# A graph network kernel: adjacency transposed by DMA in byte pairs, longer neighbour sums, feature sum on ScalarE

**Profiler page.** One profiled execution on the slowest core, in us unless ns is written; L12 is line 12 of the kernel. 1 busy time (PEld: TensorE's weight loads), 2 busy tenths in 40 slices (PEclk: granted clock), 3 DMA queues, 4 the chain that ended last, 5 costly groups with the idle time before them and its releaser, 6 DMA issues. The chain is left out here.

```text
span 2662.5 us, 50930 instructions
## 1 busy us (share of the span) xinstructions
PE 2424.6 (91%) x19027; PEld 1509.6 (57%) x19027; DVE 1979.7 (74%) x2584; ACT 646.4 (24%) x1414; POOL 411.7 (15%) x420
## 2 busy tenths in 40 slices
PE   7198886999999999896999999999999589999998
PEld 3154444999999998642333333333333244478886
DVE  3289997889999999997999999999999811212132
ACT  0277761012222222306000000021111311133332
POOL 0022225123333343500000000000000211000000
PEclk9599998999999999998999999999999899999999
DMA  4665550100111010220010001111211164202122
GB/s 115 196 202 197 201 157 22 29 24 30 34 32 36 28 35 30 81 63 28 21 34 21 27 21 33 36 45 56 63 57 30 59 217 150 77 29 88 48 75 75
DMA packets 100650, 186.41 MB, mean 70 GB/s; under 512 B 39029, under 2 KB 40109, under 8 KB 99625
## 3 DMA queue, kind: packets, MB, share of 16 engines
q1 hardware_dynamic: 73561, 150.44, 17.6%
q10 hardware_dynamic: 22800, 20.45, 2.3%
q0 software_dynamic: 4160, 13.63, 1.4%
HBM read 136.63 MB, written 47.88 MB: 69 GB/s over the span
## 5 line engine op out<-in xcount | busy, mean ns | idle before, releaser
L1309 PE MATMUL a_acc<-a_wgt,hbuf 128*32 128x416 f32 x9984 | 873.4, 513 | 8.9 <-DVE a_wgt L1265 8.9
L1265 DVE SCALAR_TENSOR_TENSOR a_wgt<-a_rho_b,f_qj,adjT 128x1664 f32<-128x1664 f32 x416 | 800.1, 1944 | 39.3 <-DMA a_rho_b<-rho 4.4
L1048 PE MATMUL a_acc<-hbuf,a_wgt 128*128 (+1 forms) x5408 | 627.7, 277 | 36.6 <-DVE a_wgt L1018 36.2
L1018 DVE SCALAR_TENSOR_TENSOR a_wgt<-a_rho_b,a_qj,adjT 128x512 f32<-128x512 f32 (+1 forms) x728 | 607.5, 875 | 55.4 <-PE a_acc L1048 16.8
L1309 PEld LDWEIGHTS a_acc<-a_wgt,hbuf 128*32 128x32 f32 x9984 | 337.3, 110 | 544.7 <-issue 544.4
L1048 PEld LDWEIGHTS a_acc<-hbuf,a_wgt 128*128 128x128 f32 x5408 | 612.3, 192 | 52.2 <-issue 48.5
L1620 PE MATMUL l_acc<-l_parts,l_cols 128*128 (+1 forms) x1352 | 308.4, 390 | 5.1 <-ACT l_cols L1603 2.9
L1620 PEld LDWEIGHTS l_acc<-l_parts,l_cols 128*128 128x128 f32 x1352 | 253.3, 188 | 60.6 <-issue 5.2
L1653 DVE SCALAR_TENSOR_TENSOR l_zres<-l_acc,l_rdeg,l_zres 128x512 f32<-128x512 f32 x26 | 19.5, 751 | 219.6 <-PEq L1626 205.4
L1603 ACT CAST l_cols<-adjT 128x512 fp32r (+3 forms) x182 | 107.1, 590 | 202.6 <-PE l_acc L1620 201.5
L1321 POOL TENSOR_TENSOR a_rstd<-a_var,a_mhalf 128x1 f32<-128x1 f32 x13 | 24.5, 1887 | 831.5 <-ACT a_var L1363 831.5
(11 more groups left out here) (180 smaller groups left out, 1716.4 us busy)
## 6 DMA issues: line engine op xcount, KB each, us to landing
l_rows<-in_adj_dram SPq DMA_DIRECT2D x25, 832.0 KB
l_rows<-in_adj_dram SPq DMA_DIRECT2D x25, 831.5 KB
a_rho_b<-rho SPq DMA_DIRECT2D x16, 832.0 KB, 4.2
x<-l_x POOLq DMA_DIRECT2D x26, 256.0 KB, 2.7
a_xin<-x ACTq DMA_DIRECT2D x26, 256.0 KB, 2.7
x<-a_xin ACTq DMA_DIRECT2D x26, 256.0 KB, 2.0
p_xin<-x SPq DMA_DIRECT2D x26, 256.0 KB, 2.7
l_xin<-x SPq DMA_DIRECT2D x26, 256.0 KB, 2.7
```

The lines of the kernel that those rows point to most:

```text
L1018: nc.vector.scalar_tensor_tensor(out=wgt[b][:, 0:w], in0=rho_b[head % 2][:, 0:w], scalar=A.qj[:, bass.ds(j, 1), head], in1=adjT[:, bass.ds ...
L1048: last = nc.tensor.matmul(bank[m][:, (i - i0) * (d + 1):(i - i0 + 1) * (d + 1)], wgt[b][:, i * P:(i + 1) * P], h[:, bass.ds(j, 1), head, : ...
L1265: nc.vector.scalar_tensor_tensor(out=wgt[:, n % W, :], in0=rho_b[u % 2][:], scalar=F.qj[:, j, head:head + 1], in1=adjT[:, j, half * FD:(ha ...
L1309: last = nc.tensor.matmul(acc[u % 2][k][32 * g:32 * g + 32, :].rearrange("p (t c) -> p t c", c=32), weights[k], streams[:, :, 32 * g:32 * ...
```

**Timings so far.**

| | before |
|---|---|
| median of 3 runs (lowest, highest) | 2672.5 us (2665.63, 2674.12) |
| the profiled execution's own time, its span | 2664.24 us, 2662.5 us |
| TensorE busy, share of the span | 2424.6 us, 91% |
| VectorE busy | 1979.7 us, 74% |
| ScalarE busy | 646.4 us, 24% |
| GpSimd busy | 411.7 us, 15% |
| mean granted TensorE clock (1 is full) | 0.968 |
| DMA queue 1: MB, share of the 16 engines' span | 150.44 MB, 17.6% |

**Reference program.**

```python
# layer 0
s = adj @ x[:, 0];  s = where(sum(adj, 1) > 0, s, 0)
x = layernorm(x + relu(x @ w_self.T + s[:, None] * sum(w_neigh, 1)))
# layer 1: 4 heads of 128
h = (x @ W) by heads;  e = leaky_relu(h.a1[i] + h.a2[j], 0.2), masked where adj[i, j] == 0
x = layernorm(x + elu(softmax_j(e) @ h))
# layer 2: 8 heads of 64, softmax of e[i, j, h] over axis 1 (j), masked in the same way
x = layernorm(x + softmax_j(e) @ g)
# layer 3
agg = (adj > 0) @ x / max(deg, 1)
x = layernorm(x + relu(concat(x @ W_self + b_self, agg @ W_nb + b_nb) @ W_comb + b_comb))
```

**Patch.** Nodes are dealt out so that each pair of tiles holds 256 consecutive nodes, the even ones in one tile and the odd ones in the other. ScalarE writes the converted rows as bytes, 3328 to a row; one DMA a tile, issued by ScalarE's queue, transposes them as 1664 two-byte elements into `adjT`, whose layout is now [node pair, tile pair, row, parity], so a reader of one tile steps over every second byte. TensorE's transposes and ScalarE's copies of them are gone. The neighbour sum runs over a whole half in one instruction instead of two; the head scores of layer 0 are two products and one reduction instead of eight products that accumulate. The sum of the layer's output over nodes, for nodes without neighbours, comes from ScalarE's copy of the transposed features (four pieces that accumulate) and not from GpSimd's additions. The first column of x is laid over the partitions by 26 small matmuls instead of a DMA through memory. In the first attention, head 0 is scaled by VectorE and the others by ScalarE instead of GpSimd, and its chunks are of 4, 4, 4, 4, 4, 3, 3 tiles. All hardware loops are written out (that part of the diff is left out here).

```diff
-CH = [(0, 7), (7, 6), (13, 7), (20, 6)]
+SIZE1 = [4, 4, 4, 4, 4, 3, 3]
+AT1 = [sum(SIZE1[:c]) for c in range(len(SIZE1))]
...
+def nodes(a, t, lo=0, hi=P):
+
+    n0 = 2 * P * (t // 2) + t % 2
+    return a[n0 + 2 * lo:min(n0 + 2 * hi - 1, N):2]
...
-                    sp.dma_start(scr["x0"][t0:t0 + n], w["x"][t0:t0 + n, 0:1].rearrange("a b -> (a b)")).then_inc(x0_stored, 16)
             first.load(sp)
...
-            sp.wait_ge(x0_stored, 2 * 16)
-            sp.dma_start(first.x0row[:, 0:N], scr["x0"][0:N].partition_broadcast(P)).then_inc(first.x0_in, 16)
...
+        @block.scalar
+        def _(act):
+            tail = (T - 1) * P
+            x0_in = w["x"][0:tail, 0:1].rearrange("(t p) a -> p (t a)", p=P)
+            with nc.allow_non_contiguous_dma("the first column of x, a row of it to a partition"):
+                act.dma_start(x0col[:, 0:T - 1], x0_in).then_inc(x0col_in, 16)
+                act.wait_ge(x0col_zero, 1)
+                for lo, hi in ((0, SPLIT), (SPLIT, TAIL)):
+                    act.dma_start(x0col[lo:hi, T - 1:T], w["x"][tail + lo:tail + hi, 0:1]).then_inc(x0col_in, 16)
+            for c in range(NCH):
+                w0 = chunk_tiles(c) * P
+                act.wait_ge(x0_done, c + 1)
+                nc.scalar.copy(first.x0row[:, c * CW:c * CW + w0], px0[c % 2][:, 0:w0]).then_inc(first.x0_in, 1)
...
+            def x0_rows():
+                pe.wait_ge(x0col_in, 3 * 16)
+                for c in range(NCH):
+                    if c >= 2:
+                        pe.wait_ge(first.x0_in, c - 1)
+                    for i in range(chunk_tiles(c)):
+                        t = c * CT + i
+                        last = nc.tensor.matmul(px0[c % 2][:, i * P:(i + 1) * P], x0col[:, t:t + 1].to_broadcast([P, P]),
+                                                ident[:], start=True, stop=True)
+                    last.then_inc(x0_done, 1)
...
-        rows_bf = [sb(f"rows_bf{i}", [P, HALF], BF16) for i in range(2)]
-        identb = sb("identb", [P, P], BF16)
+        rows8 = [sb(f"rows8_{i}", [P, NP], U8) for i in range(2)]
...
+        cols16 = adjT[:].rearrange("p b i two -> p b (i two)").bitcast(U16)
...
-                pool.wait_ge(h_ready, t + 1)
-                pool.wait_ge(hsum_done, t + 1)
-                nc.gpsimd.tensor_tensor(hsum[:].rearrange("p (h d) -> p h d", d=d), h[:, t, :, 0:d],
-                                        hsum[:].rearrange("p (h d) -> p h d", d=d), ALU.add).then_inc(hsum_done, 1)
...
-            def columns(t, hf):
-
-                pe.wait_ge(conv_done, 2 * t + hf + 1)
-                for c in (2 * hf, 2 * hf + 1):
-                    if c >= 2 or not (isinstance(t, int) and t == 0):
-                        pe.wait_ge(cols_ready, 4 * t + c - 1)
-                    for i in range(CH[c][1]):
-                        o = (CH[c][0] + i) * P - hf * HALF
-                        last = nc.tensor.transpose(tp[c % 2][:, i * P:(i + 1) * P],
-                                                   rows_bf[hf][:, o:o + P], identb[:])
-                    last.then_inc(tp_done, 1)
...
-            pe.wait_ge(hsum_done, T + 1)
-            nc.tensor.matmul(p_y[:], ones[:], hsum[:], start=True, stop=True).then_inc(hmean_done, 1)
+            skewed(body)
+
+            pe.wait_ge(xsum_ready, 1)
+            for k in range(K):
+                last = nc.tensor.matmul(p_y[:], xsum[:, k:k + 1].to_broadcast([P, P]), w1[:, k, :],
+                                        start=(k == 0), stop=(k == K - 1))
+            last.then_inc(hmean_done, 1)
...
-                    act.wait_ge(tp_done, 4 * (t - 1) + 2 * (hf + 1))
-                elif hf == 0:
+                if warm(t):
+                    act.wait_ge(cols_in[b], 8 * (t - b))
+                elif t == 0 and hf == 0:
                     act.wait_ge(pads_zero, 1)
                 if hf == 0 and warm(t):
                     act.wait_ge(s_ready, t - 1)
-                nc.scalar.activation(rows_bf[hf][:], rows[hf][:], ACT.Copy,
+                nc.scalar.activation(rows8[b][:, hf * HALF:(hf + 1) * HALF], rows[hf][:], ACT.Copy,
                                      accum_out=deg2[b][:, hf:hf + 1]).then_inc(conv_done, 1)
...
-                if isinstance(t, int) and t == 0 and hf == 0:
+            def columns(t, b):
+                if t == 0:
                     act.wait_ge(first.folds_stored, 4 * 16)
-                for c in (2 * hf, 2 * hf + 1):
-                    act.wait_ge(tp_done, 4 * t + c + 1)
-                    j0, n = CH[c]
-                    nc.scalar.copy(adjT[:, j0:j0 + n, bass.ds(t * P, P)],
-                                   tp[c % 2][:, 0:n * P].rearrange("p (n c) -> p n c", c=P)).then_inc(cols_ready, 1)
+                act.dma_start_transpose(cols16[:, :, t * P:(t + 1) * P], rows8[b][:].bitcast(U16)).then_inc(cols_in[b], 16)
...
-                nc.scalar.copy(x1T[:].rearrange("p k c -> p (k c)"), p_x1[:]).then_inc(x1T_ready, 1)
+                for k in range(K):
+                    last = nc.scalar.activation(x1T[:, k, :], p_x1[:, k * P:(k + 1) * P], ACT.Copy,
+                                                accum_out=xs[:, k, t:t + 1])
+                last.then_inc(x1T_ready, 1)
...
-                for k in range(2):
-                    if k == 1:
-                        dve.wait_ge(sum_done, 4 * t + 2 * hf + 1)
-                    nc.vector.scalar_tensor_tensor(
-                        out=prod[:, 0:HALF // 2], in0=rows[hf][:, k * HALF // 2:(k + 1) * HALF // 2], scalar=1.0,
-                        in1=x0row[:, (2 * hf + k) * HALF // 2:(2 * hf + k + 1) * HALF // 2],
-                        op0=ALU.mult, op1=ALU.mult, accum_out=s4[b][:, 2 * hf + k:2 * hf + k + 1]).then_inc(sum_done, 1)
-                dve.wait_ge(sum_done, 4 * t + 2 * hf + 2)
+                    dve.wait_ge(x0_in, NCH)
+                if t > 0 or hf > 0:
+                    dve.wait_ge(sum_done, 2 * t + hf)
+                nc.vector.scalar_tensor_tensor(
+                    out=prod[:, 0:HALF], in0=rows[hf][:], scalar=1.0, in1=x0row[:, hf * HALF:(hf + 1) * HALF],
+                    op0=ALU.mult, op1=ALU.mult, accum_out=s2[b][:, hf:hf + 1]).then_inc(sum_done, 1)
+                dve.wait_ge(sum_done, 2 * t + hf + 1)
...
-                for k in range(2 * H):
-                    last = nc.vector.scalar_tensor_tensor(
-                        out=prod[:, k * d:(k + 1) * d], in0=h[:, t, k % H, 0:d], scalar=1.0,
-                        in1=avec[:, k // H * d:(k // H + 1) * d], op0=ALU.mult, op1=ALU.mult,
-                        accum_out=scores[:, bass.ds(t, 1), k])
-                last.then_inc(score_done, 1)
+                for k in range(2):
+                    nc.vector.tensor_tensor(prod[:, k * D:(k + 1) * D].rearrange("p (h d) -> p h d", d=d), h[:, t, :, 0:d],
+                                            avec[:, k * d:(k + 1) * d].unsqueeze(1).to_broadcast([P, H, d]),
+                                            ALU.mult).then_inc(prods_ready, 1)
+                dve.wait_ge(prods_ready, 2 * t + 2)
+                nc.vector.reduce_sum(scores[:, t, 0:2 * H], prod[:, 0:2 * D].rearrange("p (h d) -> p h d", d=d),
+                                     AX.X).then_inc(score_done, 1)
...
+                if j == T - 1:
+                    dve.wait_ge(x1T_ready, T)
+                    nc.vector.reduce_sum(xsum[:], xs[:], AX.X).then_inc(xsum_ready, 1)
...
-        def scale(t, b):
-            nc.gpsimd.tensor_tensor(h[:, t, :, :], h[:, t, :, :],
-                                    self.Bj[:, t, :].unsqueeze(2).to_broadcast([P, H, d + 1]),
-                                    ALU.mult).then_inc(self.hB_ready, 1)
-        in_pairs(pool, T, scale)
...
+    def vector_scale(self, dve):
+        h = self.h
+        self.nc.vector.tensor_tensor(h[:, :, 0, :], h[:, :, 0, :], self.Bj[:, :, 0:1].to_broadcast([P, T, self.d + 1]),
+                                     ALU.mult).then_inc(self.hB0_ready, 1)
+
+    def scalar_scale(self, act):
+        h = self.h
+        act.wait_ge(self.exps_ready, 3)
+        for head in range(1, self.H):
+            for j in range(T):
+                last = self.nc.scalar.activation(h[:, j, head, :], h[:, j, head, :], ACT.Copy,
+                                                 scale=self.Bj[:, j, head:head + 1])
+            last.then_inc(self.hB_ready, 1)
...
+            A.vector_scale(dve)
...
+            for c in range(NCH):
+                w, i0 = SIZE1[c] * P, AT1[c] * P
                 for head in range(H):
...
+                            out=wgt[n % W][:, 0:w], in0=rho_b[head % 2][:, 0:w], scalar=A.qj[:, j, head:head + 1],
+                            in1=adjT[:, j // 2, i0:i0 + w, j % 2], op0=ALU.max, op1=ALU.mult).then_inc(w_ready, 1)
...
-                        in1=adjT[:, j, half * FD:(half + 1) * FD], op0=ALU.max, op1=ALU.mult).then_inc(w_ready, 1)
```

(130 more changed lines are left out.)

214 lines of the change are left out of this document (73 added, 141 removed).

**Forecast.** VectorE was taken to set layer 0's pace, GpSimd's scaling the first attention's first head, VectorE its last chunks. Gains of 28 + 12 + 9 = 49 us, some 5 less for new waits, gave 2628 us, range 2580 to 2680.

**Effect.** The edit saved 3.9% of the run time.

The changed kernel takes 2564.91 us (median of 4 runs, 2563.86 to 2568.5) against 2669.78 us (4 runs, 2665.63 to 2674.12) of the kernel before: a ratio of 0.9609, 95% interval 0.9589 to 0.963, 104.9 us less. The prediction was 2628 us, 44 less, with a range down to 2580.

What follows compares the result with a forecast made beforehand.

Steps and rivals of the forecast that it cites:

- some 5 us of loss on the start, for new waits: At the kernel's start: new waits were to take some 5 us off the summed gain of 49 us.
- 34 us from shorter work of VectorE: Layer 0: shorter VectorE sums and scores, feature sum gone from GpSimd; an estimated 1.3 us by 26 tiles gives 34 us.
- less 6 for the DMA: Layer 0: extra DMA load, 0.43 MB written a second time per tile, takes some gain back, leaving 28 of 34 us.
- about 0.5 us less: Layer 0 head scores, per tile: eight 340 ns products with reads become two of 786 ns and a 1220 ns reduction.
- The longer sums: Layer 0 neighbour sums: four 832-wide of 1124 ns plus reads become two 1664-wide of 1949 ns, saving about 0.8 us a tile.
- the 1124 ns that the prediction used: Layer 0: the time taken for each 832-wide VectorE sum, four per tile, in pricing the longer sums.
- The loss that the prediction feared: Layer 0: slow transposing DMA makes each tile wait, 14.5 us against 12.6, about 2700 us in total; slower had chance 0.16.
- the 12 us forecast for GpSimd's scaling: First attention, first head: GpSimd's scaling at 1443 ns a step gives way to VectorE's 893 ns; 26 steps give 12 us.
- The chunks of three tiles: First attention: two chunks of three tiles in place of four and two were to gain about 9 us.
- VectorE's time for 256 columns: First attention, last chunks: VectorE's 649 ns for 256 columns outlasts two tiles of TensorE's work; three tiles end that.
- The three gains that the prediction did count: Layer 0 at 28 us, the first head's scaling at 12 and the chunks of three tiles at 9, sum 49 us.

**Why the prediction was wrong.**

It forecast faster, and faster it was, but by 104.9 us where it said 44.

**The main cause was left out.** The prediction put some 5 us of loss on the start, for new waits. In fact the start gave the largest part: the first neighbour sum began at 63.4 us and not at 107.4. Before, the first column of x went through memory in two copies of 1664 and 1663 four-byte elements. The first had landed by 30.46 us; the second crept at 27 packets a microsecond with a DMA share of 0.12 until about 86 us and was reported as landed at 93.68, while SyncE's queue stood 62 us at the loads behind it and the broadcast of the column could not start. With the new way of the column alone the kernel before took 2620.72 us, 48.4 us less; with only the old way put back the changed kernel lost about 50 us; and with the old way kept but the pieces cut to 1664, 1648 and 15 elements the kernel before took 2613.99 us, 62.8 less than beside it, with the first sum 49.5 us earlier than in the profiled run before. Issuing the old copies from ScalarE's queue freed SyncE's loads and still took 2691.13 us, 22 us more: it is the copy, not the queue that it stood in. The failure is one of reading: the prediction looked for what sets the pace in the middle of layer 0 and never at the first 107 us, where the profile before shows DMA shares of 0.08 to 0.14 from 24 to 80 us, and from 60 to 86 us no engine at work.

The two copies also differ in how they landed: the piece of 1664 was reported by 16 separate increments of its semaphore, the piece of 1663, after one right behind its issue, by a single one at 93.68 us. A share of 0.12 is 1.9 of 16 engines, but overlapping packets count twice in it, as a window at 20 us with a share of 1.10 shows. The Trainium skill, in "DMA: Bandwidth & Descriptors", section "Why a DMA increments its semaphore by 16 and not by 1", says that a DMA is spread over the largest number of engines, up to 16, that divides the slowest dimension of both its sides. By that rule 1663, a prime, goes to one engine, and 1664 and 1648 to 16. The trace agrees, with 1, 16 and 16 increments behind the issue; it does not name the engines.

**The loops were left out.** The prediction did not count the hardware loops that are written out. That alone took the kernel before from 2669.12 to 2639.89 us: 15 us of it in the first attention, 8 in layer 0, 4 about the second projection, by the stages of the trace. In the first attention a head of four tiles behind the first chunk fell from 24.4 to 23.7 us on average. The Trainium skill, in "Advanced Engine Details and Errata", section "Control Flow Timing", gives a branch about 51 ns and a compare-and-branch about 108 ns; a head had five turns of its loop, so an estimate from that page is 0.26 to 0.54 us a head. The measured 0.7 is more. A fixed price for each turn does not fit either, since the second to fourth heads of the first chunk took 23.2 us with the loops and without; why the later heads pay stays open.

**VectorE in layer 0: the mechanism was right, the size was off.** The prediction took 34 us from shorter work of VectorE, less 6 for the DMA. VectorE did set the pace there and still does (47.12 of 50 us). But of the 21.0 us that layer 0 gained 8.3 are the loops', which leaves 12.7. The term that failed is the head scores, "about 0.5 us less" a tile: it is 0.45 us more. The products of 340 ns were counted with their reads of the accumulator (added up in full, 138 ns each, the rows would even give 1.0 us less), yet in the trace a read overlaps the next product, and one starts every 0.25 us; with the old form put back in the changed kernel layer 0 took 286.1 us and not 293.9. The longer sums came out near the 0.8 us a tile that they were given, but only half for the reason given. Two of 832 columns with their reads take 2.36 us to the next instruction, one of 1664 takes 2.10, which is 0.5 us a tile. The rest is GpSimd's addition, which stretched VectorE's sums while both ran: the 1124 ns that the prediction used is a mean, the median is 1032, and the 92 ns between them over 104 sums are 9.6 us, 0.37 a tile. By these figures 13.0 + 9.6 - 11.7 = 10.9 of the 12.7 us are accounted for, as an estimate; neither the addition nor the end of TensorE's transposes was run by itself.

**The transposing DMA.** The loss that the prediction feared did not come, although the DMA share rose to 0.92: VectorE waits 7.5 us in all of layer 0 for the adjacency's rows, 7.7 before. A transpose lands in 4.9 us (median), with about 10 us of a tile to do so. Leaving it out was not tried.

**The first attention.** The first head went from 38.8 to 26.0 us: the 12 us forecast for GpSimd's scaling fit, and with the loops alone written out that head still took 39.4 us; the new scaling was not run by itself. The chunks of three tiles were forecast at 9 us; the last eight heads went from 160.6 to 153.1 us, but from 155.3 with the loops alone, so the new sizes are worth about 2. VectorE's time for 256 columns was the right limit; what was missed is that three tiles leave VectorE as the limit as well (a head of three takes 19.2 us, where three quarters of 23.7 would be 17.8).

Added up by the stages of the profiled runs: 44.0 for the start, 27.4 for the loops, 13.4 for the first head, 2.2 for the chunks and 12.7 for the rest of layer 0 make 99.7, against the 100.4 between the two spans (the medians lie 104.9 apart). The three gains that the prediction did count, 49 us, measured 28.3; that the time still fell below its range is the work of the two parts that it left out.

**What to carry to other kernels.**

Look at the start and the end of a profile before its busy middle: a long stretch with low engine and DMA shares, behind a DMA of many small elements, was worth more here than shaving the busiest engine. Check the element count of a copy whose only dimension is long: here a piece of 1663 elements cost 50 to 60 us that 1648 and 15 did not. Price a replaced instruction from the distance between starts in the timeline, not from busy times added up, and count a rewrite of loops as a change of its own.

**What the runs showed of the hardware that was not expected.**

- A DMA of 1663 four-byte elements moved 27 packets a microsecond at a DMA share of 0.12, and its semaphore got a single increment at its end where 1664 elements gave 16; recut to 1664, 1648 and 15 elements, the column was in memory about 15 us after the last piece was issued (at 24.6 us; the broadcast that waits for it went out at 39.81), where it took about 70 us.
- GpSimd's addition of two 128x512 operands and VectorE's sums of two operands hold each other up. In the kernel before an 832-wide sum that started behind the addition took 1.94 us, and 1.02 without it; where the sum started first, it kept its 1.03 us, and the addition took 2.01 us and not 1.17 (two stretches of the timeline):

```profile
222.12 1.17 POOL L387 TENSOR_TENSOR hmean<-hbuf,hmean 128x512 f32<-128x512 f32 x1 [6.38 <-ACT hbuf L524]
...
222.24 1.94 DVE L565 SCALAR_TENSOR_TENSOR l_prod<-l_rows,l_x0row 128x832 f32<-128x832 int32 x1
```

```profile
211.03 1.03 DVE L565 SCALAR_TENSOR_TENSOR l_prod<-l_rows,l_x0row 128x832 f32<-128x832 int32 x1
211.08 2.01 POOL L387 TENSOR_TENSOR hmean<-hbuf,hmean 128x512 f32<-128x512 f32 x1 [7.20 <-ACT hbuf L524]
```

The Trainium skill, in "SBUF — State Buffer", section "Who interferes with whom", says that a VectorE instruction with two SBUF inputs contends with a GpSimd instruction that reads SBUF; this pair agrees, with 0.92 us.

- Reads of VectorE's accumulator of about 135 ns cost almost nothing between products: eight pairs took 2.14 us.
- ScalarE's queue spends 1.5 us on issuing a transposing DMA of 0.43 MB, 26 times; no engine's wait in layer 0 is put down to it by name, though ScalarE's next copy shows 1.7 us of "issue" behind each.
